# A two-layer decoder block on one core: another self-attention pipeline (three score banks, maxima split by GpSimd and turned by DMA, outputs filed feature-major and divided later), and the feed-forward weights inspected during the attention

### What does this kernel compute?

```python
def _L0_attn_ref(x, basis_q, phase_q, amp_q, ..., basis_o, phase_o, amp_o):
    def holo_linear(x, basis, phase, amp):
        resonance = jnp.einsum('bli,hi->blh', x, basis)
        w = amp * jnp.cos(phase)
        return jnp.einsum('blh,oh->blo', resonance, w)
    q, k, v = (split_heads(holo_linear(...)) for each of q, k, v)
    attn = jnp.einsum('bhqd,bhkd->bhqk', q, k) * head_dim ** (-0.5)
    attn = jax.nn.softmax(attn, axis=-1)
    out = jnp.einsum('bhqk,bhkd->bhqd', attn, v)
    return holo_linear(out in token order, basis_o, phase_o, amp_o)

def _L0_ffn_ref(x, w1_w, w1_s, w2_w, w2_s, h1_w, h1_s, h2_w, h2_s, w3_w, w3_s):
    h = silu(_tlin(x, w1_w, w1_s)) * _tlin(x, w2_w, w2_s)
    h = gelu(_tlin(h, h1_w, h1_s), approximate=False)
    h = gelu(_tlin(h, h2_w, h2_s), approximate=False)
    return _tlin(h, w3_w, w3_s)          # _tlin: x @ w.T * s, w in {-1, 0, 1}
```

### What was edited?

In the self-attention every loop is written out. The scores have three banks in place of two, and the product with the values follows the scores by two steps in place of one. The units of maxima take every eighth query, so that a slot's 128x8 maxima are in the order of a row as they lie; GpSimd splits them into two parts and a DMA writes each as a row. TensorE's turns of maxima and of outputs, and VectorE's divisions, are gone. ScalarE's copy of a slot's output is filed by five DMAs, feature-major, with the sums apart. Stacks are loaded by 8 DMAs in place of 12, as soon as the slot's scores are made.

In the finishing stage VectorE inverts the sums, TensorE spreads them over the features by a product with a 0/1 matrix, and VectorE multiplies; the turns and ScalarE's copies there are gone.

GpSimd fetches one unit of feed-forward weights per slot during the attention and marks which values are whole in bfloat16. The feed-forward block reads that mark at its start, and its first chunk leaves the low products out too, as do ScalarE's sums of the low parts.

```diff
         sp.dma_start(stack[row:row + rows], one.broadcast_to([rows // DH, DH, one.shape[-1]])).then_inc(ready, 16)
-def load_halves(sp, n, stack, dram, order, ready):
+def load_halves(sp, n, stack, dram, places, ready):
     src = dram.rearrange("t b (h d) c -> t (b h) d c", d=DH)
     for base in (0, UPPER):
-        for place, part in enumerate(order):
+        for place, parts in places:
             row = base + place * DH
-            sp.dma_start(stack[row:row + DH].bitcast(F32), src[part, n.times(1)]).then_inc(ready, 16)
+            rows = (parts.stop - parts.start) * DH
+            sp.dma_start(stack[row:row + rows].bitcast(F32), src[parts, n]).then_inc(ready, 16)
...
     NKT = S // P
+    STEPS = SLOTS * NKT
+    LEAD = NKT + NKT // 2
+    LAG = 2
     EB = 4
+    SB = 3
     ROWS = PAIRED + 2
-    STACK_LOADS = 12
-    HALF = NKT // 2
-    STEP_O, STEP_M = 2, 4
+    Q_PLACES = ((0, slice(0, 1)), (1, slice(0, 2)))
+    K_PLACES = ((0, slice(0, 2)), (2, slice(0, 1)))
+    STACK_LOADS = 8
+    OUTS = 16 * 5
...
-        max_rows = sb("max_rows", [TPB, 4, 2, P], F32R)
+        max_parts = sb("max_parts", [P, 4, 2, TPB], F32R)
         out_raw = sb("out_raw", [P, 2, 2 * P], F32)
-        inv_sum = sb("inv_sum", [P, 2, 2, 4], F32)
         pm = psum("ps_max", [P, 2, 2 * CH], F32)
-        pscore = psum("ps_score", [P, 2, CH], F32)
+        pscore = psum("ps_score", [P, SB, CH], F32)
         po = psum("ps_out", [P, CH], F32)
-        pmisc = psum("ps_misc", [P, CH], F32)
...
+            def load(n):
+                r = n % 4
+                load_halves(sp, n, q_stack[:, r, :], G.q_dram, Q_PLACES, ready[r])
+                load_halves(sp, n, k_stack[:, r, :], G.k_dram, K_PLACES, ready[r])
             def rows(n):
-                r = n.ring()
-                sp.wait_ge(row_done, n.times(1, 1))
+                r = n % 4
...
-                                 max_rows[:, r, part, :].bitcast(F32)).then_inc(rows_in[r], 16)
...
+                                 max_parts[:, r, part, :].bitcast(F32)).then_inc(rows_in[r], 16)
+            def out(s):
+                b, h = s // HEADS, s % HEADS
+                p = h % 8 * DH
+                sp.wait_ge(out_read, s + 1)
+                sp.dma_start(G.sums[h:h + 1, b, :], out_raw[DH::VW, s % 2, :]).then_inc(out_filed[s % 2], 16)
+                for j in range(4):
+                    sp.dma_start(G.A_fm[p:p + DH, 2 * b + h // 8, j * 2 * P:(j + 1) * 2 * P],
+                                 out_raw[j * VW:j * VW + DH, s % 2, :]).then_inc(out_filed[s % 2], 16)
...
+            rows(0)
+            for s in range(SLOTS):
+                if s >= 1:
+                    out(s - 1)
+                if s + 1 < SLOTS:
+                    rows(s + 1)
+                if s + 4 < SLOTS:
+                    sp.wait_ge(score_made, 2 * NKT * (s + 1))
+                    load(s + 4)
+            out(SLOTS - 1)
+            for par in range(2):
+                sp.wait_ge(out_filed[par], OUTS * (SLOTS // 2))
...
+            def fetch(u):
+                n = unit_cols(u)
+                src = G.ffn_units[u] if u < UNITS - UNITS_D else G.ffn_w3[u - (UNITS - UNITS_D)]
+                pool.dma_start(G.w_raw[:, u % 2, 0:n], src).then_inc(weights_in[u % 2], 16)
+            def inspect(u):
+                n = unit_cols(u)
+                w = G.w_raw[:, u % 2, 0:n]
+                pool.wait_ge(weights_in[u % 2], 16 * (u // 2 + 1))
+                pool.tensor_copy(nearest[:, 0:n], w).then_inc(whole_step, 1)
+                pool.wait_ge(whole_step, 4 * u + 1)
+                pool.tensor_tensor(w, w, nearest[:, 0:n], ALU.subtract).then_inc(whole_step, 1)
+                pool.wait_ge(whole_step, 4 * u + 2)
+                pool.tensor_scalar(whole[:, 0:n], w, 0.0, None, ALU.is_equal).then_inc(whole_step, 1)
+                pool.wait_ge(whole_step, 4 * u + 3)
+                pool.tensor_tensor(G.all_whole[:, 0:n], G.all_whole[:, 0:n], whole[:, 0:n],
+                                   ALU.mult).then_inc(whole_step, 1)
+                pool.wait_ge(whole_step, 4 * u + 4)
+                if u + 2 < UNITS:
+                    fetch(u + 2)
...
+            def split_max(n):
+                r = n % 4
+                pool.wait_ge(max_done, NKT * (n + 1))
+                pool.tensor_copy(max_parts[:, r, 0, :], neg_max[:, r, :]).then_inc(max_hi, 1)
+                pool.wait_ge(max_hi, n + 1)
+                pool.tensor_tensor(max_parts[:, r, 1, :], neg_max[:, r, :], max_parts[:, r, 0, :].bitcast(F32),
+                                   ALU.subtract).then_inc(max_split, 1)
+            pool.memset(G.all_whole[:], 1.0).then_inc(rounded, 1)
+            pool.wait_ge(rounded, 1)
+            fetch(0)
+            fetch(1)
+            for n in range(4):
+                copy_values(n)
+            for n in range(SLOTS):
+                split_max(n)
+                if n < UNITS:
+                    inspect(n)
+                if n >= 1 and n + 3 < SLOTS:
+                    copy_values(n + 3)
...
-            def max_turn(n, index):
-                pe.wait_ge(max_done, n.times(NKT, NKT))
-                if index is not None:
-                    pe.wait_ge(misc_done, index)
-                pe.transpose(pmisc[0:TPB, 0:P], neg_max[:, n.ring(), :], G.ident[:]).then_inc(misc_made, 1)
...
-            def out_turn(s, index):
-                pe.wait_ge(out_read, s.times(1, 1))
-                pe.wait_ge(misc_done, index)
-                for h in range(2):
-                    mm = pe.transpose(pmisc[:, h * P:(h + 1) * P], out_raw[:, s.ring(2), h * P:(h + 1) * P], G.ident[:])
-                mm.then_inc(misc_made, 1)
...
+            def max_half(u, h):
+                n, m = u // NKT, u % NKT
+                r, rows = n % 4, slice(UPPER, UPPER + PAIRED)
+                if h == 0 and m == 0:
+                    pe.wait_ge(ready[r], 16 * STACK_LOADS * (n // 4 + 1))
+                if h == 0 and u >= 2:
+                    pe.wait_ge(max_done, u - 1)
+                mm = pe.matmul(pm[:, u % 2, h * CH:(h + 1) * CH], q_stack[rows, r, m::TPB],
+                               k_stack[rows, r, h * CH:(h + 1) * CH], start=True, stop=True)
                 if h == 1:
                     mm.then_inc(max_made, 1)
...
+            def score(i, h):
+                s, t, g = i // NKT, i % NKT, 2 * i + h
+                r = s % 4
+                if t == 0 and h == 0:
+                    pe.wait_ge(rows_in[r], 32 * (s // 4 + 1))
+                if g >= SB:
+                    pe.wait_ge(exp_done, g - SB + 1)
+                pe.matmul(pscore[:, g % SB, :], k_stack[0:ROWS, r, t * P:(t + 1) * P],
+                          q_stack[0:ROWS, r, h * CH:(h + 1) * CH], start=True, stop=True).then_inc(score_made, 1)
+            def pv(i):
+                s, t = i // NKT, i % NKT
+                if t == 0:
+                    pe.wait_ge(values_in, s + 1)
+                    if s >= 1:
+                        pe.wait_ge(out_read, s)
+                pe.wait_ge(exp_done, 2 * i + 2)
+                for j in range(4):
+                    mm = pe.matmul(po[j * VW:(j + 1) * VW, 0:2 * P], values[:, s % 4, t, :],
+                                   probs[:, i % EB, j * 2 * P:(j + 1) * 2 * P], start=(t == 0), stop=(t == NKT - 1))
+                mm.then_inc(pv_done, 1)
             pe.wait_ge(const, 2)
-            for u in range(NKT + HALF):
-                max_unit(Slot(0, u // NKT), u % NKT)
-            max_turn(Slot(0, 0), None)
+            for u in range(LEAD):
+                for h in range(2):
+                    max_half(u, h)
             pe.wait_ge(rows_set, 16)
-            run_slots(pe, 0, SLOTS - 1, 1, SLOTS - 4, slot)
-            pv(Slot(0, SLOTS - 1), NKT - 1)
-            out_turn(Slot(0, SLOTS - 1), 2 * SLOTS - 1)
+            for i in range(STEPS):
+                for h in range(2):
+                    score(i, h)
+                    if i + LEAD < STEPS:
+                        max_half(i + LEAD, h)
+                if i >= LAG:
+                    pv(i - LAG)
+            for i in range(STEPS - LAG, STEPS):
+                pv(i)
...
+                act.wait_ge(pv_done, NKT * (s + 1))
+                if s >= 2:
+                    act.wait_ge(out_filed[s % 2], OUTS * (s // 2))
+                act.activation(out_raw[:, s % 2, :], po[:, 0:2 * P], ACT.Copy).then_inc(out_read, 1)
+            for i in range(STEPS):
+                for h in range(2):
+                    g = 2 * i + h
+                    act.wait_ge(score_made, g + 1)
+                    if h == 0 and i >= EB:
+                        act.wait_ge(pv_done, i - EB + 1)
+                    act.activation(probs[:, i % EB, h * CH:(h + 1) * CH], pscore[:, g % SB, :], ACT.Exp).then_inc(exp_done, 1)
+                    if i % NKT == LAG - 1 and h == 0 and i >= NKT:
+                        read_out(i // NKT - 1)
+            read_out(SLOTS - 1)
...
-            def max_row(n, index):
```

(173 more changed lines are left out.)

27 lines of the change are left out of this document (1 added, 26 removed).

### What did one profiled run look like?

The page is one execution under the profiler, slowest core; times in us unless marked ns, Lnnn a source line. Parts: engine busy times, 40 slices in busy tenths (PEclk is TensorE's granted clock), DMA queues, the critical chain, the costliest instruction groups (busy, mean ns, idle before and its releaser), DMA issues. The chain is left out here.

```text
span 1623.3 us, 25868 instructions
## 1 busy us (share of the span) xinstructions
PE 1311.9 (81%) x7901; PEld 776.8 (48%) x7901; DVE 1039.4 (64%) x2076; ACT 877.8 (54%) x1483; POOL 210.2 (13%) x354
## 2 busy tenths in 40 slices
PE   5689999999997277699989999979425578874885
PEld 1324444444344033588878788854114233343663
DVE  3368999999937276633365666627988567744547
ACT  3347777777755166566565757526512335643232
POOL 0000000000000011020020202033560100022400
PEclk9559999999998599799999999989767779986997
DMA  9412222223102320133334534300000421104001
GB/s 346 153 39 75 64 75 62 78 61 77 40 1 74 89 73 33 40 106 102 90 118 123 161 118 158 127 2 1 0 0 1 117 66 53 45 14 144 10 1 65
DMA packets 74938, 121.80 MB, mean 75 GB/s; under 512 B 23627, under 2 KB 44012, under 8 KB 74356
## 3 DMA queue, kind: packets, MB, share of 16 engines
q1 hardware_dynamic: 74484, 119.89, 24.4%
q0 software_dynamic: 384, 1.05, 0.2%
HBM read 100.11 MB, written 20.34 MB: 74 GB/s over the span
## 5 line engine op out<-in xcount | busy, mean ns | idle before, releaser
L705 DVE TENSOR_REDUCE a_neg_max<-a_ps_max 128x1 f32<-128x1024 f32 x256 | 307.7, 1222 | 63.7 <-PE a_ps_max L602 52.6
L689 ACT ACTIVATE a_probs<-a_ps_score 128x512 f32<-128x512 f32 x512 | 277.9, 595 | 116.2 <-PE a_ps_score L619 112.8
L1609 PE MATMUL f_ps_h<-f_h_hi,f_w_hi 128*128 128x512 f32 x640 | 252.4, 394 | 8.8 <-DVE f_w_lo L1600 4.4
L1609 PE MATMUL f_ps_h<-f_h_lo,f_w_hi 128*128 128x512 f32 x640 | 250.9, 392 | 0.0
L619 PE MATMUL a_ps_score<-a_q_stack,a_k_stack 50*128 50x512 f32 x512 | 222.8, 485 | 5.8 <-DMA a_q_stack<-a_max_rows 5.6
L602 PE MATMUL a_ps_max<-a_k_stack,a_q_stack 48*128 48x512 f32 x512 | 218.2, 494 | 9.5 <-DMA a_k_stack<-k_parts 8.1
L630 PE MATMUL a_ps_out<-a_probs,a_values 128*32 128x256 f32 x2048 | 168.9, 402 | 0.4 <-ACT a_probs L689 0.4
L619 PEld LDWEIGHTS a_ps_score<-a_q_stack,a_k_stack 50*128 50x128 f32 x512 | 91.1, 190 | 130.6 <-ACT a_probs L689 113.1
L1600 DVE TENSOR_TENSOR f_w_lo<-w_raw,f_w_hi 128x1024 fp32r<-128x1024 f32 (+1 forms) x96 | 111.7, 1165 | 51.9 <-ACT f_w_hi L1595 51.8
L1609 PEld LDWEIGHTS f_ps_h<-f_h_hi,f_w_hi 128*128 128x128 f32 x640 | 121.3, 190 | 38.2 <-DVE f_w_lo L1600 4.8
L1609 PEld LDWEIGHTS f_ps_h<-f_h_lo,f_w_hi 128*128 128x128 f32 x640 | 121.3, 190 | 24.9
(11 more groups left out here) (335 smaller groups left out, 2210.0 us busy)
## 6 DMA issues: line engine op xcount, KB each, us to landing
w_raw<-in_ffn_units SPq DMA_DIRECT2D x80, 512.0 KB, 3.3
a_q_stack<-q_parts SPq DMA_DIRECT2D x192, 64.0 KB, 2.2
a_k_stack<-k_parts SPq DMA_DIRECT2D x192, 64.0 KB, 2.2
qx_parts<-p_split_parts SPq DMA_DIRECT2D x32, 192.0 KB, 2.4
q_parts<-ps_split_parts SPq DMA_DIRECT2D x8, 512.0 KB
k_parts<-ps_split_parts SPq DMA_DIRECT2D x8, 512.0 KB
w_raw<-in_ffn_w SPq DMA_DIRECT2D x16, 256.0 KB, 2.6
wmat<-in_wmat SPq DMA_DIRECT2D x1, 3584.0 KB, 15.2
```

What stands on the lines that cost most here:

```text
L689: act.activation(probs[:, e, h * CH:(h + 1) * CH], pscore[:, h, :], ACT.Exp).then_inc(exp_done, 1)
L705: dve.tensor_reduce(neg_max[:, n.ring(), m:m + 1], pm[:, m % 2, :], AX_X, ALU.max, negate=True).then_inc(max_done, 1)
L1609: mm = pe.matmul(out, w[:, slot, wcols], x, start=(first and n == 0), stop=(last and n == len(pairs) - 1))
```

### How long did it take before?

| what | value |
|---|---|
| time, median of 3 | 1619.89 us (1615.67 to 1620.19) |
| profiled execution | 1624.98 us, span 1623.3 us |
| mean granted TensorE clock | 0.889 of full speed |
| TensorE matmul busy | 1311.9 us (81%) |
| VectorE busy | 1039.4 us (64%) |
| ScalarE busy | 877.8 us (54%) |
| GpSimd busy | 210.2 us (13%) |

### What was expected?

It took TensorE to bound the feed-forward block and VectorE the self-attention, with GpSimd perhaps pacing its first 20 slots. The sum was 1620 - 40 + 2 - 31 + 8 = 1559 us, range 1528 to 1597 us.

### Did it help?

New time over old: 1.105, so slower.

The changed kernel takes 1787.16 us (median of 4, 1778.88 to 1799.02) against 1618.01 us: a ratio of 1.105, 95% interval 1.0985 to 1.1117. The profiled execution took 1799.02 us, its span is 1796.9 us, and its mean granted TensorE clock is 0.764 where it was 0.889.

The account below looks back on a forecast made before the run.

Parts of the forecast that it names:

- GpSimd as the possible pace setter: Self-attention, first 20 slots: GpSimd's four passes, copy, split and fetch take 9 to 12 us, taken as 11 us a slot.
- The way to a slower kernel that I had named: Self-attention: GpSimd at 14 us a slot makes twenty slots 46 us longer, finish costs 8, near 1636 us; slower 0.04.
- The gain of 31 us in the attention: Self-attention: from 376 us to 345 us, with 11 us a slot in the first 20 and 10.4 in the other 12.
- VectorE's reduction of 1.22 us would become the floor: Self-attention: VectorE sets the pace, floor 8 x 1.22 = 9.8 us a slot, 10.4 expected with some waits.
- The feed-forward block, 40 us less: Feed-forward block, bounded by TensorE: chunk 0 without low products should cost what chunk 1 costs, saving 39 to 40 us.
- The question ahead of it whether the weights are whole: Start of the feed-forward block: the check moves there, partly hidden behind the first splits, charged 2 us.
- The finishing stage, 8 us more: Finishing stage: last DMAs' drain, inversion of sums and multiplication on VectorE, instead of ScalarE's copies, cost about 8 us.

### Why was the prediction wrong?

**The main cause had no term in the sum.** I forecast 1559 us and the kernel took 1787.16 us. The cause is that the change merges the loads of queries and keys into the stacks, 8 DMAs per slot of the attention (one head of one batch) instead of 12. The prediction says nothing of it: in its sum these loads stood at nothing. A merged load has two parts of the queries or keys as the outermost dimension of its source. With it, 4 KB packets run on two DMA engines for some 10 us in each slot, an estimate from four loads of 32 packets over two engines at 0.16 us each. The kernel before with nothing changed but these loads took 1811.13 us instead of 1620.01 us; the changed kernel with only these loads put back took 1598.19 us instead of 1787.16 us. Both ways the loads are worth about 190 us. The Trainium skill, "DMA: Bandwidth & Descriptors", section "Why a DMA increments its semaphore by 16 and not by 1", states that a DMA runs on the largest number of engines up to 16 that divides the outermost sizes of both its sides. By that rule 2 and 32 give two engines, and the traces agree: during the attention exactly two packets of 4 KB are in flight for 48% of the time in the changed kernel and for 51% in the kernel before with merged loads, against 3% in either kernel with single loads.

**How 10 us of transfer became 190 us of time.** The row maxima of each slot go by DMA into the query stack before its scores can start. They are 256 pieces of 32 bytes, and the 32 that fall to the two busy engines wait there. In a slot at full clock the rows landed 7 us after their issue instead of 2 us, and TensorE paused 3.5 us at the start of the next slot. After that pause its granted clock was 0.50 for 61.4 us, of which it was busy 61.18 us. At this clock a step takes 2.19 us instead of 1.37 us, long enough to hide the late rows; when the clock rose, the rows were late again, and it fell again. That happened seven times: every pause over 0.6 us for the maxima, from 1.18 to 6.42 us long, begins at full clock, and each of the seven falls comes 1.2 to 4.7 us after the start of one. So the attention ran at a mean clock of 0.58. The kernel before had no pause over 0.6 us there, and the changed kernel with the loads put back none over 1.12 us; both kept the full clock to the end of the attention once they had it. The pauses are the smaller part: TensorE was idle 27.6 us in the 544 us of the exponentials, whose span grew by 167.8 us; the rest goes with the lower clock. The Trainium skill, "TensorE: Matmul & The Clock Gate", section "HAM oscillation — how this bites in real kernels", describes this pattern, a wait for DMA long enough to throttle the clock anew in each turn. This trace agrees: the pause of 3.5 us is followed by the half clock, and so is the one of 1.18 us. The prediction asked which engine sets the pace and never what a late DMA would do to the clock; the clock of the kernel before, 0.96 on average over its attention, was taken as given.

**The start.** The exponentials begin at 119.1 us instead of 89.0 us; I had no term for this. The first product on the loaded stacks starts 13 us later, and the first score waits for its rows of maxima until 118.26 us, 17.6 us after their issue; the loads of later slots were issued ahead of them. With the loads put back the start is at 89.3 us, with the weight fetches still there.

**GpSimd as the possible pace setter.** The prediction gave GpSimd's new inspection of the feed-forward weights 9 to 12 us per slot and let it set the pace of the first 20 slots, at 11 us, since the next maxima might queue behind it. Measured, the passes take 1.03, 2.13, 2.78 and 2.12 us, with fetch, split and copy 9.3 us. The size was right, and it was off the path: without fetch and inspection the kernel still took 1766.66 us. The way to a slower kernel that I had named, GpSimd at 14 us per slot and a time of 1636 us, was the wrong mechanism and far too small.

**The gain of 31 us in the attention.** Even with the loads put back it is 7 us (368.7 instead of 375.8 us), 11.5 us a slot instead of the 11 and 10.4 us forecast. The step that failed is that VectorE's reduction of 1.22 us would become the floor. TensorE sets the pace, since the maxima now read every eighth query as weights: 0.324 us for such a load instead of 0.184 us, twice per step, and VectorE waits. With adjacent queries in their place and the loads put back a step at full clock took 1.30 us instead of 1.43 us, which are the 10.4 us a slot of the forecast, with the inspection still running. The rows also still land a little late: products wait 8.9 us for them over 32 slots. The Trainium skill, "SBUF — State Buffer", section "Door 1: The DMA port swizzle", in its note on cachelines, says that accesses that cross from one 16-byte line to the next are slower; queries 32 bytes apart do so at each element, and the slower load measured here agrees in direction.

**The feed-forward block, 40 us less.** Right in sign and mechanism and close in size: from first to last product it takes 322.7 us instead of 367.0 us, 44.3 us less. The question ahead of it whether the weights are whole was charged 2 us; from the product before it to the block's first product it is 5.4 instead of 4.4 us.

**The finishing stage, 8 us more.** Too small: from the last exponential to the stage's last product it takes 59.5 instead of 39.9 us, 19.6 us more, and still 14.1 us more with the loads put back. VectorE inverts the second batch's sums on 16 partitions at the stage's start, 3.3 us for each 512 values, and its first multiplication stands behind both:

```profile
670.59 6.55 DVE L1477 RECIPROCAL sums<-sums 16x512 f32<-16x512 f32 x2 [26.16 <-PEq L518]
677.08 1.21 DVE L1470 TENSOR_TENSOR AT<-end_ps_turn,A 128x512 f32<-128x512 f32 x2
```

TensorE had begun to spread the inverted sums at 670.59 us and then waited 4.0 us for that multiplication. These 6.55 us are the part that a row shows; the rest of the 19.6 us was not taken apart.

So the parts that the sum did hold, with the merged loads taken out, come to 22 us of gain by the medians (1598.19 instead of 1620.01 us) and to 34 us in the two profiled executions (1589.1 instead of 1623.3 us of span), a third to a half of the 61 us forecast.

### What carries over to other kernels?

Before fewer, larger DMAs are welcomed, read the outermost dimension of both their sides: a pair of parts as the outer dimension put a 128 KB load on two of 16 engines, and a small transfer that everything waits for stood behind it. Where TensorE sets the pace, a pause of a few microseconds is not priced by its length: price it with the stretch at half clock that may follow, here 61 and 113 us, and look at pauses of little more than 1 us too. Read the step time at each of the two clock levels separately before asking which engine limits.

### What did the runs show of the hardware?

- After pauses of 1.18 to 6.42 us TensorE ran at its lower clock for 34 to 113 us in the changed attention, although it worked with hardly a pause; in the kernel with single loads pauses of at most 1.12 us left the full clock in place for 333 us. With adjacent queries five falls of the clock came behind pauses of 1.23 to 1.83 us, and two pauses of 1.25 and 1.52 us had none behind them; what makes the difference was not tried.
- A weight load of 48x128 values that lie 32 bytes apart took 0.324 us, one of adjacent values 0.184 us.
- VectorE's reciprocal took 6.53 us over 16 partitions x 1024 values (in the changed kernel, at 637.90 us), some 6.4 ns per value of a partition, and a reduction over 1024 values of PSUM only 1.22 us.
